# A four-layer edge/node network on one core: rotated segment sums, an early fill, thin radial products, and ScalarE making part of the last product in two layers

## The diff under test

Seven parts. (1) `prepare`: the fill of the sorted tables is set by GpSimd, and its stores go out in `count_nodes`; ScalarE's queue issues the weight loads in `prepare`, and `weights` (scaling) comes after `count_nodes`. (2) For k = 0 the edges are sorted by tile of nodes only: the one-hot `hot_lo` is a constant, made once. `count_nodes` has two buffers of each one-hot. (3) The carries of an edge layer come one or two products later. (4) In layers 1 and 3 VectorE makes the last product for chunks 0 and 1; ScalarE makes it for 2 and 3, with six multiplies of 128x64 after its `hidden`. (5) `rbf` in `attention_edges` takes 64 rows for each chunk, in alternate halves of the array, in place of 128 rows. (6) `attention_sums` is written with four buffers and turned steps; ScalarE's queue stores every half slot's sum at its own place in `agg[2]`, directly. (7) The node stage after it gathers the last rows by indirect DMA, as the other layers do.

```diff
 def prepare / count_nodes
-            for a in range(8):            # SyncE, in prepare, waited for there
-                sp.dma_start(view[a], fill[k]...).then_inc(sem["stored"], 16)
+            for a in range(8):            # SyncE, in count_nodes; place_edges waits
+                sp.dma_start(view[a], s.fill[k]...).then_inc(s.fill_stored, 16)
+            load_weights(act, d, s, w)    # ScalarE's queue, in prepare
 def onehots(dve, s, hot_hi, hot_lo, k, turn):
     a = dve.tensor_tensor(hot_hi[:, :, :], ...)
+    if k == 0:
+        return (a,)
     b = dve.tensor_tensor(hot_lo[:, :, :], ...)
 def edge_layer
+            def spread_ws(j):
+                past(act, ws_made, j)
+                past(act, summed, j - 2, 2)
+                for g in (2, 3):
+                    for i in range(3):
+                        act.activation(msg[j.mod(2)][:, g, 96 * (i + 1):96 * (i + 1) + CS], w_xs[j.mod(2)][:, g, :],
+                                       ACT.Copy, scale=pay[j.mod(4)][:, g, 3 + i:4 + i]).then_inc(spread_made, 1)
             def step(j):                  # ScalarE
                 if (j + 2).real():
                     copy_attr(j + 2)
...
                     hidden(j + 2)
+                if not cross and j.real():
+                    spread_ws(j)
             def back(j):                  # TensorE
                 past(pe, product_steps, j, PRODUCT)
+                if not cross:
+                    past(pe, spread_made, j, 2 * 3)
             def product(j):               # VectorE
-                if cross and (j - 1).real():
-                    carry(j - 1, 0)
                 past(dve, w_made, j, 2)
                 if cross:
                     st.did(dve.tensor_tensor(msg[h][:, :, 0:CS], w[:, :, 0:CS], xs, ALU.mult))
+                    st.did(dve.tensor_tensor(vec[:, :, :, 0:CS], ...))
+                    if (j - 1).real():
+                        carry(j - 1, 0)
+                    st.did(dve.tensor_tensor(vec[:, :, :, CS:CS + CV], ...))
                     if (j - 1).real():
                         carry(j - 1, 1)
-                    st.did(dve.tensor_tensor(vec[:, :, :, 0:CS], ...))
-                    st.did(dve.tensor_tensor(vec[:, :, :, CS:CS + CV], ...))
...
-                    st.did(dve.tensor_tensor(vec[:, :, :, 0:CS], wide(ws[:, :, :]), spread(y, 3, CS), ALU.mult))
+                    st.did(dve.tensor_tensor(vec[:, 0:2, :, 0:CS], spread(ws[:, 0:2, :], 2, 3), spread(y[:, 0:2], 3, CS),
+                                             ALU.mult))
 def attention_edges
-                for g in range(G):
-                    mm = pe.matmul(w_ps[:, g, 0:224], at_in[:, :], wt["rbf"][:, 224 * g:224 * (g + 1)], ...)
+                for g in (0, 2, 1, 3):
+                    h, m = g // 2, g % 2
+                    mm = pe.matmul(w_ps[:, g, 0:224], at_in[64 * h:64 * (h + 1), :],
+                                   wt["rbf"][64 * h:64 * (h + 1), 224 * m:224 * (m + 1)], ...)
 def attention_sums                        # written anew
-                        pool.indirect_dma_start(out=d.agg[2], out_offset=...out_row..., in_=acc[at][:, :], ...)
-                    st.did(dve.tensor_copy(out_row[at][:, :], s.out_row[:, col]))
+                    act.dma_start(slot(rows_out, act, j)[:, h].rearrange("a p f -> (a p) f"), acc[at][:, :])
+            def step(j):                  # VectorE
+                if (j + 1).real():
+                    weigh(j + 1)
+                if (j + 2).real():
+                    lead(j + 2)
+                if j.real():
+                    carry(j, 0)
+                if (j + 2).real():
+                    onehot(j + 2)
+                if j.real():
+                    carry(j, 1)
 def node_stage
-            if layer in (0, 1, 3):
+            if layer >= 0:                # GpSimd: last rows of agg by indirect DMA
```

More of the change, by code:

```diff
@@ L130, in _ @@
             sp.dma_start(vec3[:, :, :], d.vec3).then_inc(sem["vec3_in"], 16)
[L131 to L134, removed]
-                for a in range(8):
-                    sp.dma_start(view[a], fill[k][:, :, :].rearrange("p r w -> p (r w)")).then_inc(sem["stored"], 16)
-                    stores += 1
             sp.wait_ge(sem["rows_made"], 4)
             for k in range(2):
[L140 to L143, removed]
+                sp.dma_start(d.keyrow[k].rearrange("(r x) -> r x", x=512), krow[k][:, :]).then_inc(s.rows_stored, 16)
+                sp.dma_start(d.hirow[k].rearrange("(r x) -> r x", x=512), hrow[k][:, :]).then_inc(s.rows_stored, 16)
+            sp.wait_ge(s.rows_stored, 64)
         @block.gpsimd
@@ L149, in _ @@
             pool.iota(part[:, :], [[0, 1]], base=0, channel_multiplier=1).then_inc(sem["iota_done"], 1)
+            for k in range(2):
+                pool.memset(s.fill[k][:, :, :], 1.0).then_inc(sem["filled"], 1)
+            pool.wait_ge(sem["filled"], 2)
+            pool.memset(s.fill[0][:, :, 1], 0.0).then_inc(sem["filled"], 1)
+            pool.memset(s.fill[1][:, :, 1], 0.0).then_inc(sem["filled"], 1)
+            pool.memset(s.fill[1][:, :, 30], 0.0).then_inc(sem["filled"], 1)
         @block.scalar
@@ L212, in sb @@
             return ctx.enter_context(nc.sbuf_tensor(name, shape, dt))
-        hot_hi = [sb(f"hist_hi{k}", [P, OCT, HI], BF16) for k in range(2)]
-        hot_lo = [sb(f"hist_lo{k}", [P, OCT, P], BF16) for k in range(2)]
+        hot_hi = [[sb(f"hist_hi{k}{u}", [P, OCT, HI], BF16) for u in range(2)] for k in range(2)]
+        hot_lo = [[sb(f"hist_lo{k}{u}", [P, OCT, P], BF16) for u in range(1 + k)] for k in range(2)]
         zero = sb("zero_hist", [P, P], BF16)
@@ L239, in count_nodes, with _ @@
         block = ctx.enter_context(nc.Block())
+        @block.sync
+        def _(sp):
+            for k, table in enumerate((d.sorted_s, d.sorted_d)):
+                view = table.rearrange("(a p r) w -> a p (r w)", a=8, p=P)
+                for a in range(8):
+                    sp.dma_start(view[a], s.fill[k][:, :, :].rearrange("p r w -> p (r w)")).then_inc(s.fill_stored, 16)
         @block.gpsimd
@@ L246, in _ @@
         def _(pe):
-            pe.wait_ge(sem["zeroed"], 1)
+            pe.wait_ge(sem["zeroed"], 2)
             for k in range(2):
                 pe.matmul(table[k], zero[:, 0:HI], zero[:, :], start=True, stop=False, skip_group_check=True)
[L251 to L257, removed]
+            with pe.Fori(0, TURNS // 2) as t:
+                for u in range(2):
+                    for k in range(2):
+                        pe.wait_ge(sem[f"hot{k}"], (2 * t + u + 1) * (1, 2)[k])
+                        for c in range(OCT):
+                            mm = pe.matmul(table[k], hot_hi[k][u][:, c, :], hot_lo[k][u * k][:, c, :], start=False,
+                                           stop=False, skip_group_check=True)
+                        mm.then_inc(sem[f"used{k}"], 1)
             pe.wait_ge(sem["dve2"], 2)
@@ L276, in _, with hots @@
             dve.memset(zero[:, :], 0.0).then_inc(sem["zeroed"], 1)
-            with dve.Fori(0, TURNS) as t:
+            dve.tensor_scalar(hot_lo[0][0][:, :, :], spread(s.lane[:, :], 1, OCT), 0.0, None, ALU.is_equal
+                              ).then_inc(sem["zeroed"], 1)
+            def hots(u, t, again):
                 for k in range(2):
-                    dve.wait_ge(sem[f"used{k}"], t)
-                    for ins in onehots(dve, s, hot_hi[k], hot_lo[k], k, t):
+                    if again:
+                        dve.wait_ge(sem[f"used{k}"], 2 * t + u - 1)
+                    for ins in onehots(dve, s, hot_hi[k][u], hot_lo[k][u * k], k, 2 * t + u):
                         ins.then_inc(sem[f"hot{k}"], 1)
+            for u in range(2):
+                hots(u, 0, False)
+            with dve.Fori(0, TURNS // 2 - 1) as t:
+                for u in range(2):
+                    hots(u, t + 1, True)
             st = Steps(dve, sem["steps"])
@@ L814, in product @@
                     if (j - 1).real():
+                        carry(j - 1, 0)
+                    st.did(dve.tensor_tensor(msg[h][:, :, 0:CS], w[:, :, 0:CS], sc[:, :, 0, 0:CS], ALU.mult))
+                    if (j - 1).real():
                         carry(j - 1, 1)
-                    st.did(dve.tensor_tensor(msg[h][:, :, 0:CS], w[:, :, 0:CS], sc[:, :, 0, 0:CS], ALU.mult))
                     st.wait(at_dot)
@@ L1789, in attention_sums, with slot @@
         sum_ps = [s.bank[b][:, 0:fw] for b in range(4)]
-        LEAD, MSG = 3, 1
-        flat = lambda x: x.rearrange("(j h p g) w -> j p h (g w)", h=2, p=P, g=G // 2)
+        rows_in = [x.rearrange("(j h p g) w -> j p h (g w)", h=2, p=P, g=G // 2) for x in (d.value, d.logit, d.best)]
+        rows_out = d.agg[2].rearrange("(j h p) w -> j h p w", h=2, p=P)
         block = ctx.enter_context(nc.Block())
+        def slot(x, eng, j):
+            at = j.n if j.r is None else eng.snap(j.times(1))
+            return x[bass.ds(at, 1)]
@@ L1794, in _, with bank_of @@
```

(119 more changed lines are left out.)

192 lines of the change are left out of this document (69 added, 123 removed).

## The computation

```python
w = silu(edge_scalars @ fcW1) @ fcW2              # 192 path weights of each edge
xs, xv = s[dst or src], v[dst or src]             # gathered node features
msg_s = [w0 * xs, w3 * einsum('emi,ei->em', xv, y)]
msg_v = [(w1 * xs)[:, :, None] * y[:, None, :],   # "the last product"
         w2[:, :, None] * xv * y0]
agg = segment_sum([msg_s, msg_v], seg, num_segments=N)
# layer 2: alpha = softmax over the segment; agg = segment_sum(alpha * value, dst, N)
```

## Baseline

| | |
|---|---|
| median of 3 runs | 6104.66 us (6093.04 to 6111.84) |
| profiled execution | 6079.03 us, span 6077.3 us |
| busy: TensorE, VectorE, GpSimd, ScalarE | 4681.1, 4551.3, 3875.9, 2665.3 us |
| `prepare` and weights | 0 to 97 us |
| `count_nodes` | 97 to about 248 us: VectorE busy without a gap |
| `place_edges` | about 248 to 1402 us: GpSimd's idle time is all "issue" |
| layer 0 | about 1440 to 2215 us |
| layers 1 and 3 | about 2330 to 2940 and 5330 to 5940 us: VectorE busy 199 of 200 us in the middle |
| attention edges | about 3110 to 4725 us: TensorE busy 189 of 200 us in the middle |
| attention sums | about 4810 to 5290 us, granted clock 0.50 |
| one weight product of `paths` from 64 rows of 128x224 (line 731) | 928 records, 120.8 us busy |
| one ScalarE multiply of 128x64 (line 1412) | 464 records, 122.4 us busy |

### Its profile

One profiled execution on the slowest core, in us unless ns is written; L12 is line 12 of the kernel. 1 busy time (PEld: TensorE's weight loads), 2 busy tenths in 40 slices (PEclk: granted clock), 3 DMA queues, 4 the chain that ended last, 5 costly groups with the idle time before them and its releaser, 6 DMA issues. The chain is left out here.

```text
span 6077.3 us, 113414 instructions
## 1 busy us (share of the span) xinstructions
PE 4681.1 (77%) x25383; PEld 3419.6 (56%) x25383; DVE 4551.3 (75%) x14625; ACT 2665.3 (44%) x8541; POOL 3875.9 (64%) x3467
## 2 busy tenths in 40 slices
PE   2776666664888878888769999999999566678886
PEld 1544444442444436555458888888888455555555
DVE  5966666662888876999758777777777566689995
ACT  0021111113777754333237777777777222233332
POOL 0177777774555543777528888888887166467773
PEclk9999999999999998999879999999999655599998
DMA  4133333332555563555613332333234244345554
GB/s 193 36 95 94 93 92 89 92 94 78 146 149 147 147 133 88 148 150 150 119 56 82 84 85 83 83 85 83 83 83 84 59 94 91 78 124 150 148 150 84
DMA packets 671560, 638.50 MB, mean 105 GB/s; under 512 B 339686, under 2 KB 589574, under 8 KB 670326
## 3 DMA queue, kind: packets, MB, share of 16 engines
q1 hardware_dynamic: 517558, 407.56, 21.9%
q0 software_dynamic: 153920, 229.97, 17.7%
HBM read 387.92 MB, written 266.52 MB: 108 GB/s over the span
## 5 line engine op out<-in xcount | busy, mean ns | idle before, releaser
L653 POOL DMA_INDIRECT l_nodes<-table,l_pay x1392 | 1381.9, 993 | 812.7 <-issue 276.4
L741 PE MATMUL pair<-l_msg,l_hot 128*128 128x384 f32 (+1 forms) x2784 | 1079.8, 532 | 341.3 <-DVE l_msg L820 211.9
L677 ACT ACTIVATE l_scaled<-l_nodes,l_pay 128x160 f32<-128x160 f32 x2320 | 777.7, 415 | 753.3 <-DMA l_nodes<-table,l_pay 647.4
L1376 POOL DMA_INDIRECT att_there<-table2s,att_pay x464 | 792.0, 1707 | 267.8 <-issue 155.7
L741 PEld LDWEIGHTS pair<-l_msg,l_hot 128*128 128x128 f32 x2784 | 511.0, 193 | 750.9 <-issue 574.2
L444 PE MATMUL pair<-now,place_hot_t 26*128 26x128 f32 x1664 | 658.2, 497 | 0.0
L525 POOL DMA_INDIRECT sorted_s<-place_pay,sorted_row x416 | 416.6, 1001 | 312.5 <-issue 312.5
L424 ACT ACTIVATE now<-pair 26x128 f32<-26x128 f32 x832 | 222.1, 267 | 897.1 <-PE pair L442 896.5
L525 POOL DMA_INDIRECT sorted_d<-place_pay,sorted_row x416 | 478.2, 1150 | 126.8 <-issue 126.8
L1376 POOL DMA_INDIRECT att_here<-table2d,att_pay x464 | 452.6, 975 | 141.4 <-issue 141.4
L836 DVE SCALAR_TENSOR_TENSOR l_acc<-l_acc,keep,pair 128x384 f32<-128x384 f32 (+1 forms) x696 | 445.9, 641 | 124.5 <-PE pair L741 124.1
(11 more groups left out here) (342 smaller groups left out, 11463.7 us busy)
## 6 DMA issues: line engine op xcount, KB each, us to landing
agg<-l_acc SPq DMA_DIRECT2D x464, 192.0 KB
agg<-l_acc SPq DMA_DIRECT2D x232, 240.0 KB
krow<-keyrow SPq DMA_DIRECT2D x104, 512.0 KB, 5.9
value<-att_value SPq DMA_DIRECT2D x116, 320.0 KB
sum_value<-value SPq DMA_DIRECT2D x116, 320.0 KB
l_nodes<-table,l_pay POOLq DMA_INDIRECT x1392
sorted_s<-fill SPq DMA_DIRECT2D x8, 2001.0 KB
l_pay<-sorted_s SPq DMA_DIRECT2D x116, 138.0 KB
```

Of the source, the lines that this page charges most:

```text
L653: pool.indirect_dma_start(out=nodes[b][:, g, :], out_offset=None, in_=table, in_offset=bass.IndirectOffsetOnAxis(ap=pay[b][:, g, 1:2].bitc ...
L677: act.activation(scaled[j.mod(2)][:, g, i, :], nodes[b][:, g, :], ACT.Copy, scale=y).then_inc(scaled_made, 1)
L741: mm = pe.matmul(sum_ps[g // 2], hot[j.mod(2)][:, g, :], msg[j.mod(2)][:, g, :], start=(g % 2 == 0), stop=(g % 2 == 1))
L1376: pool.indirect_dma_start(out=rows[:, g, :], out_offset=None, in_=table, in_offset=bass.IndirectOffsetOnAxis(ap=pay[j.mod(4)][:, g, at:at ...
```

## A guess before measuring

The prediction costed each stage by its own limit, since stages follow one another behind barriers. Its terms summed to -320 us, giving 5785 us, range 5680 to 5900 us, with chances of 0.97 faster, 0.01 no change, 0.02 slower.

## Measured

Faster: a run takes 5.6% less time than it did.

The changed kernel takes 0.9439 of the time before, with a 95% interval of 0.9376 to 0.9502, so about 5757 us against 6098.85 us. That ratio counts the three of six executions with a mean granted clock of 0.82 to 0.84 (5728.29 to 5782.98 us); the other three, at 0.68 to 0.69, took 6682.15 to 6796.66 us, longer than any of the kernel before. The profiled one, 6784.66 us, is one of these: TensorE had a clock of 0.50 through all of its attention edges.

The account below looks back on a forecast made before the run.

Parts of the forecast that it names:

- Start and counting: Start: counting begins near 31 us, not 97, -58 us; counting, held by VectorE, loses half of hist_lo, -52 us.
- Placing: Placing stage: held by GpSimd's issue of the scatters, so the missing place_lo gives nothing, 0 us.
- Layer 0: Layer 0: the later carry hides about two thirds of VectorE's 106.7 us wait for the sums, -70 us.
- Layers 1 and 3, the ScalarE part: Layers 1 and 3: a closed loop through TensorE and ScalarE makes slots 5.5 us instead of 5.25, +50 us.
- Attention edges: Attention edges: TensorE sets the pace; radial products fall from 208.7 to 120.8 us with 64 rows, -75 us.
- ScalarE's loop and the stores of the sums: Layers 1 and 3, attention sums: 6.5 us loop slots (+290 us), stores cancel the sums' gain, about 6150 us; slower: 0.02.
- Attention sums: Attention sums: row copies go and buffers deepen, so a slot falls from 4.1 to about 3.0 us, -130 us.
- The node stage behind the sums: Node stage after the attention sums: it now gathers, +15 us.

## Afterwards

### Why the prediction was right, and where its terms were off

The forecast was 5785 us (5680 to 5900), the sum of -320 us from eight terms; the measured ratio of 0.944 means about 5757 us. The main cause of the outcome lies in three stages in which a wait or work of the pace-setting engine went away: the start with the counting (-120.5 us), the carries of layer 0 (-108 us), and the attention sums (-103 us in the profiled execution). Of these, layer 0 was shown by a run with only that part put back; the other two are read from the traces.

- **Start and counting, forecast -110 us, measured -120.5 us.** Counting was to begin at 31 us once the fill's stores and the weights no longer stand ahead of it, and to lose half of the one-hots hist_lo that VectorE makes there. It began at 29.8 us and took 91 us in place of about 150. VectorE was busy in 149.9 of 151 us before and in 90.65 of 91 us after, so every microsecond taken from it counted; TensorE, expected to be close behind, had 57.9 us of busy time and was not.
- **Placing, forecast 0, measured -1.4 us.** VectorE lost the one-hot of one of the two sorts, and nothing came of it: its busy time fell from 710 to 613 us and the stage stayed. That fits GpSimd's issue of 832 scatters as what sets the pace (its idle time at them was all "issue" before); no run changes the scatters.
- **Layer 0, forecast -70 us, measured -108 us.** The mechanism was right and the size was off: VectorE had waited 106.7 us for the sums ahead of its carries, and I assumed that two thirds would be hidden. Nearly all were (6.6 us are left). With only the two carries put back the layer went from 650.6 to 761.3 us, and the wait to 113.4 us; the coarser order of the edges is worth nothing there.
- **Layers 1 and 3, the ScalarE part, forecast +50 us, measured +9 us for both.** VectorE was to give half of its last product to ScalarE, and a loop through TensorE and ScalarE was to make a slot 5.5 us long in place of 5.25; for 232 slots that is 58 us, put down as 50. The loop that was forecast is there: back, hidden, tanh, six multiplies, next back, in 5.34 us a slot, with 0.23 us between the last multiply and the next product. The estimate was 5.5 us: it took the multiplies at 1.65 us where they took 1.53, and tanh and the hops at 0.58 where they took about 0.55. A slot in the middle of layer 1 took 5.26 us before, so 5.34 us is a loss of some 19 us in 232 slots; why only 9 us show from first to last carry is not shown. With VectorE making all four chunks again layer 1 took 622.3 us, against 628.9 before and 633.6 after: the later carries alone are a gain of 7 and 8 us in the two layers, and ScalarE's two chunks cost 11 to 13 us a layer. With one chunk in place of two the layer took 603.1 us: the same idea is a gain while the loop is shorter than VectorE's slot. With `hidden` issued ahead of `back` it took 612.9 us with the same work.
- **Attention edges, forecast -75 us, measured -33 us in the best profile (1584 to 1551 us) and up to 1005 us longer.** This step failed: the term took the saved work of TensorE as saved time, at an unchanged clock. That TensorE sets the pace is right, and at full clock a slot took 12.7 to 12.8 us with 64-row products against 13.3 with 128-row ones, which would be 58 to 70 us for 116 slots. But in the best profile the radial products kept TensorE busy for 68 us less than in the kernel with 128-row ones, and the whole stage only for 26 us less (1461 against 1487 us). Above all, what was missed is the clock. With 128-row products the mean granted clock of the stage was 0.98; with 64-row products it was 0.95 in the best profile, where the stage took 1551 us against 1578, and 0.66 in another, where at least 1200 us ran at 0.50 and 22.2 us a slot and the whole took 2080 us. In the profile of the changed kernel all of the stage ran at 0.50, in 2589 us. With only the radial products put back to 128 rows the kernel took 0.9455 of the time before (0.9427 to 0.9483), in four executions of 5737 to 5774 us; with them at 64 rows it took 0.9439 (0.9376 to 0.9502) in three executions, which can't be told from that, and 6682 to 6797 us in the other three. The prediction named ScalarE's loop and the stores of the sums as the way to a slower kernel; this one, by which half of the executions came out 10 to 11% slower than the kernel before, it did not name. The Trainium skill (TensorE: Matmul & The Clock Gate, The mechanism, in Part 3) states that products in different row groups of the array overlap in time. The rows agree: 928 records of 224 columns kept TensorE busy for 208.1 us from 128 rows and for 139.9 us from 64 rows, in the profile at 0.95.
- **Attention sums, forecast -130 us, measured -103 us** in the profiled execution (465.5 to 362.8 us) and -122 us in the kernel with 128-row products (343 us). A slot takes 3.1 us where 3.0 were forecast. The copies of row numbers are gone as expected (34.1 us). A larger wait was not named: before, ScalarE loaded its table 58 times in this stage, and VectorE waited 120.2 us for its exponentials. After, it loads it once and VectorE waits 0.6 us.

Groups of this stage, before and after:

```profile
L1861 DVE TENSOR_TENSOR sum_msg<-sum_value,sum_msg 128x640 f32<-128x640 f32 x116 | 95.7, 825 | 120.2 <-ACT sum_msg L1826 120.2
...
L1826 ACT ACT_TABLE_LOAD x58 | 74.4, 1283 | 233.4 <-DVE sum_hot L1852 233.4
```

```profile
L1895 DVE TENSOR_TENSOR sum_msg<-sum_value,sum_msg 128x640 f32<-128x640 f32 x116 | 94.9, 818 | 0.6
...
L1840 ACT ACT_TABLE_LOAD x1 | 1.3, 1283 | 47.2 <-PEq L87 47.2
```

The timeline of the kernel before has a load in every second slot. A slot without one, then a slot with one:

```profile
5002.25 0.82 DVE L1861 TENSOR_TENSOR sum_msg<-sum_value,sum_msg 128x640 f32<-128x640 f32 x1 [0.38 <-ACT sum_msg L1826]
...
5005.26 1.28 ACT L1826 ACT_TABLE_LOAD   x1 [3.13 <-DVE sum_hot L1852]
...
5006.89 0.82 DVE L1861 TENSOR_TENSOR sum_msg<-sum_value,sum_msg 128x640 f32<-128x640 f32 x1 [1.74 <-ACT sum_msg L1826]
```

VectorE waits 1.74 us with a load and 0.38 us without, so an estimate from these rows puts 58 x 1.36 = 79 of the 120.2 us down to the loads. The Trainium skill (ScalarE: Activation LUTs, What ACT_TABLE_LOAD costs) gives about 1283 ns for a load, and the trace has the same 1283 ns. The granted clock of the stage was 0.50 before and 0.69 after, which may be a part of the gain too. How the stage's gain divides between the loads that went, the exponentials made two slots ahead, the clock and the direct stores is argued from these rows; no run separates them.

- **The node stage behind the sums, forecast +15 us, measured +12 us** (88.7 to 100.6 us from the last store to the first carry of layer 3), the price of gathering the last rows by indirect DMA.

The total came out well partly because the misses offset one another: 10 and 38 us more at the start and in layer 0, 41 us less loss in layers 1 and 3, against at least 42 us less in the attention edges and 8 to 27 us less in the sums. The total stands only for the executions in which the clock held in the attention edges.

### What to carry to other kernels

Before work is moved to an idle engine, follow the chain that comes back to it: six multiplies on a ScalarE that was busy for 37% of layer 1 closed a loop through two in-order queues and cost 11 to 13 us a layer, and three of them gained 16 to 19 us against all on VectorE. A wait for another engine's result inside the pace-setting engine's program can be bought back nearly whole by doing two products first (108 us in layer 0). Work taken from an engine is worth its time only in a stage which that engine paces: half of VectorE's one-hots gave 60 us in counting and nothing in placing. Less work for the pace-setting engine is not yet less time: look at the granted clock of the stage in more than one execution.

### What the runs showed of the hardware

Two things were not expected.

- The granted clock in the attention edges. With 64-row radial products at alternate halves of the array it fell to 0.50, that is 1.2 GHz, for a part or all of the stage in the profile of the changed kernel and in those of three that differ from it in layer 0 or in layers 1 and 3 alone, while TensorE was busy for 98% of the stretch at 0.50 in the two profiles where this was read; the stage then took 2073 to 2589 us, where 1551 us is the best seen. That one, with `hidden` issued ahead of `back` in layers 1 and 3, only dipped for short stretches. In the one profile with 128-row products in the changed kernel, and in the kernel before, the clock stayed at 2.4 GHz but for the ends. Over all executions: of ten with 64-row products six had a mean granted clock of 0.68 to 0.75 and took 6221 to 6860 us, and four had 0.82 to 0.84 and took 5684 to 5783 us; the four with 128-row products in the changed kernel had 0.84 and took 5737 to 5774 us, and the thirteen of the kernel before took 6072 to 6112 us. The four with 128-row products ran on another chip than the kernels that differ from the changed one elsewhere. So the 64-row products go with the fall of the clock; that they cause it, what in them does, and whether the chip has a part in it is not shown.
- The clock fell to 0.50 in placing as well, from about 130 us on in the changed kernel, where it was 1.00 before; this cost nothing (1096.5 against 1097.9 us). TensorE's own busy time there was 767 us in both, so in this stage the lower clock shows in neither.
